# Stacked query and key terms: from a trip through memory to products with 0/1 matrices

### What does this kernel compute?

```python
ac = jnp.einsum('bihd,bjhd->bhij', q, k)
bd_full = jnp.einsum('bihd,phd->bhip', q, p)          # p: 255 relative positions
rel = jnp.arange(Ss)[:, None] - jnp.arange(Ss)[None, :] + (Ss - 1)
bd = bd_full[:, :, jnp.arange(Ss)[:, None], rel]      # row i is shifted by i
att = jax.nn.softmax((ac + bd) * scale, axis=-1)
attn_out = jnp.einsum('bhij,bjhd->bihd', att, v).reshape(Bs, Ss, Ds) @ wo
src = src + attn_out
...
h = jax.nn.relu(jnp.einsum('bsd,edh->bseh', x2, keys))
moe_out = jnp.einsum('bseh,ehd,bse->bsd', h, values, gate)
return src + moe_out
```

### What does the change do?

The relative layer's stack is now made on chip: TensorE multiplies the parts with 0/1 matrices (`selectors`, built once by GpSimd) into a bank, which puts each row where the stack has it, and ScalarE copies the bank to the stack, in four pieces per batch. The store and the load through memory are gone. The rows of the relative products have four buffers in place of two; the added two lie over the cross layer's value and output weights, which are no longer needed by then. The key blocks of the cross layer lie in the value weights' tiles in place of the stack and the shifted rows, and the zeroing of blocks becomes part of GpSimd's order. The stack has two buffers in place of three. The constants of the scheduler are others, and so is the order on each engine; among them the start of the staging of weights that it assumes (39.6 us in place of 25). `WARM_BEFORE` and `WARM_AFTER` are zero: the function for filler products issues none.

```diff
-STACKS = 3
+STACKS = 2
...
+WARM_BEFORE, WARM_AFTER = 0, 0
...
-HASTE = [-5000, 0, 0, -2000, -5000, 0, 5000, 2000, 5000, 0, 0, 0]
+HASTE = [-4231, -75, -184, -1667, -3196, 109, 4892, 7481, 3856, 86, 7534, 4092]
...
-            add("sp", "place", n, part, 1500, [("low", n, 0)] + ([("scores", n - 2, units(n) - 1)] if b >= 2 else []), moves=180, last=180)
+            add("sp", "place", n, part, 2400, [("low", n, 0), ("clear", 2 if layer else 0, 0)] + ([("scores", earlier(n, 2), units(n) - 1)] if b >= 2 else []), moves=180, last=180)
         if rel:
-            early = [("load", n - 2, 0)] if b >= 2 else []
-            add("sp", "store", n, 0, 1950, [("low", n, 0)] + early, moves=1460, last=360)
-            add("sp", "load", n, 0, 500, [("store", n, 0), ("scores", n - STACKS, units(n - STACKS) - 1) if b >= STACKS else ("scores", step(CROSS, B - 1), 3)], moves=1460)
+            free = [("scores", earlier(n, STACKS), 3), ("rel", earlier(n, STACKS), 7)] if b >= STACKS else []
+            for piece in range(4):
+                bank = shared if piece % 2 else 3
+                add("pe", "stack", n, piece, 520, [("low", n, 0), ("selectors", 0, 0)], takes=bank)
+                add("act", "stack_copy", n, piece, 500, [("stack", n, piece)] + free, frees=bank)
...
-                j = 4 * b + u
-                two, four = ((step(RELATIVE, (j - i) // 4), (j - i) % 4) for i in (2, 4))
+                four = step(RELATIVE, b - 1), u
                 for h in (2 * u, 2 * u + 1):
                     half = (n, h - 1) if h else (step(RELATIVE, b - 1), 7)
-                    add("pe", "rel", n, h, 220, [("load", n, 0), ("pos_load", 0, 0), ("rel_copy", *half)])
-                    add("act", "rel_copy", n, h, 480, [("rel", n, h), ("rel_store", *two)])
+                    add("pe", "rel", n, h, 220, [("stack_copy", n, u // 2), ("pos_load", 0, 0), ("rel_copy", *half)])
+                    add("act", "rel_copy", n, h, 480, [("rel", n, h), ("rel_store", *four)])
                 add("sp", "rel_store", n, u, 450, [("rel_copy", n, 2 * u + 1)], moves=1460)
                 add("sp", "rel_load", n, u, 450, [("rel_store", n, u), ("exp", *four)], moves=730)
 
...
+        relrows = [relrow[:, 0], relrow[:, 1]] + [weights[CROSS][:, 2 * i:2 * i + 2].rearrange("p w k d -> p (w k) d") for i in range(2)]
+        selectors = sb("selectors", [P, 2, 2, GROUPS, P], F16)
+
...
-        cross_keys = [per_block(bd[:].rearrange("p u h s -> p (u h s)").bitcast(F16), BLOCKS), per_block(stack[:, 0:2].rearrange("p n q u k s -> p (n q u k s)"), BLOCKS)]
+        cross_keys = [per_block(vals[i][:, E // 2:].rearrange("p e d -> p (e d)"), BLOCKS) for i in range(2)]
...
-                def store_parts(n):
-
-                    b = batch(n)
-                    if b >= 2:
-                        sp.wait_ge(stack_loaded[(b - 2) % STACKS], 16 * ((b - 2) // STACKS + 1))
-                    sp.wait_ge(qk_split, n + 1)
-                    q, k = qk_scratch[b % 2][0], qk_scratch[b % 2][1]
-                    sp.dma_start(k.rearrange("p (i j) w -> p i (j w)", i=2),
-                                 parts[:, n % SLOTS, 1].rearrange("p j w -> p (j w)").unsqueeze(1).to_broadcast([P, 2, 2 * KT * S])).then_inc(parts_stored[b % 2], 16)
-                    for j in range(2):
-                        sp.dma_start(q[:, j:TERMS:2], parts[:, n % SLOTS, 0]).then_inc(parts_stored[b % 2], 16)
-
-                def load_stack(n):
-
-                    b = batch(n)
-
-                    sp.wait_ge(scores_done, unit_index(n - STACKS + 1 if b >= STACKS else step(RAGGED, 0), 0))
-                    sp.wait_ge(parts_stored[b % 2], 48 * (b // 2 + 1))
-                    src = bass.AP(qk_scratch[b % 2], 0, [[D, P], [32 * TERMS * D, 2 * GROUPS], [1, D]])
-                    sp.dma_start(stack[:, b % STACKS].rearrange("p q u k s -> p (q u) (k s)"), src).then_inc(stack_loaded[b % STACKS], 16)
-
                 def store_rel(n, u):
                     b = batch(n)
                     sp.wait_ge(rel_copied, 8 * b + 2 * u + 2)
-                    sp.dma_start(rel_scratch[b, u].rearrange("h i r -> i h r"), relrow[:, u % 2]).then_inc(rel_stored[u], 16)
+                    sp.dma_start(rel_scratch[b, u].rearrange("h i r -> i h r"), relrows[u]).then_inc(rel_stored[u], 16)
 
...
+                def set_selectors():
+
+                    pool.wait_ge(ident_loaded, 16)
+                    nc.gpsimd.memset(selectors[:].rearrange("p i w r c -> p (i w r c)").bitcast(F32), 0.0).then_inc(selectors_zeroed, 1)
+                    pool.wait_ge(selectors_zeroed, 1)
+                    own = m["ident"].unsqueeze(2).to_broadcast([P, P, 2])
+                    for i in range(2):
+                        for part in range(2):
+                            terms = selectors[:, i, part].rearrange("p r (c u) -> p (r c) u", u=TERMS)
+                            nc.gpsimd.tensor_copy(terms[:, :, part::2] if i else terms[:, :, 2 * part:2 * part + 2], own).then_inc(selectors_set, 1)
+
...
+                def stack_terms(n, piece):
+
+                    i, t = divmod(piece, 2)
+                    pe.wait_ge(selectors_set, 4)
+                    pe.wait_ge(qk_split, n + 1)
+                    take(shared_bank(n) if t else 3, "stack")
+                    bank = banks[shared_bank(n) if t else 3]
+                    for r in range(GROUPS):
+                        for part in range(2):
+                            ins = nc.tensor.matmul(bank[:, r * S:(r + 1) * S], selectors[:, i, part, r], parts[:, n % SLOTS, i, part, t * S:(t + 1) * S], start=(part == 0), stop=(part == 1))
+                    ins.then_inc(stack_done, 1)
+
...
+                def stack_copy(n, piece):
+
+                    i, t = divmod(piece, 2)
+                    b = batch(n)
+                    if b >= STACKS:
+                        act.wait_ge(scores_done, unit_index(earlier(n, STACKS) + 1, 0))
+                        act.wait_ge(rel_done, 8 * (b - STACKS) + 8)
+                    act.wait_ge(stack_done, 4 * b + piece + 1)
+                    bank = banks[shared_bank(n) if t else 3]
+                    nc.scalar.activation(stack[:, b % STACKS, i, :, t, :], bank[:].rearrange("p (r s) -> p r s", r=GROUPS), ACT.Copy).then_inc(stack_copied, 1)
+
                 def rel_copy(n, h):
                     b, u, i = batch(n), h // 2, h % 2
                     act.wait_ge(rel_done, 8 * b + h + 1)
 
-                    if u >= 2:
-                        act.wait_ge(rel_stored[u - 2], 16 * (b + 1))
-                    else:
-                        wait(act, rel_stored[u + 2], 16 * b)
-                    nc.scalar.activation(relrow[:, u % 2, 2 * i:2 * i + 2, :], bF[:].rearrange("p (h r) -> p h r", h=2), ACT.Copy).then_inc(rel_copied, 1)
+                    if b:
+                        act.wait_ge(rel_stored[u], 16 * b)
+                    elif u >= 2:
+                        act.wait_ge(o_done, step(CROSS, B - 1) + 1)
+                    nc.scalar.activation(relrows[u][:, 2 * i:2 * i + 2, :], bF[:].rearrange("p (h r) -> p h r", h=2), ACT.Copy).then_inc(rel_copied, 1)
```

More of the change, by code:

```diff
@@ L50 @@
 COLS = ("cross_bq", "cross_bk", "ragged_bq", "ragged_bk", "ragged_g", "ragged_b", "ln1_g", "ln1_b", "ln2_g", "ln2_b")
-SEQUENCE = [(layer, b) for layer in (CROSS, RAGGED, RELATIVE) for b in range(B)]
+SEQUENCE = [(CROSS, 0), (CROSS, 1), (CROSS, 2), (CROSS, 3), (RAGGED, 0), (RAGGED, 1), (RAGGED, 2), (RAGGED, 3), (RELATIVE, 0), (RELATIVE, 1), (RELATIVE, 2), (RELATIVE, 3)]
 def step(layer, b):
@@ L73, in before, with earlier @@
     return step(kind(n) - 1, batch(n))
+def earlier(n, by):
+    return step(kind(n), batch(n) - by)
 def units(n):
@@ L120, in output_bank, with step_of @@
     return (5, 6)[i] if q > CHUNKS and q % 2 else (4, 7)[i]
+def step_of(k):
+    return next(n for n in range(STEPS) if k < unit_index(n + 1, 0))
 def last_in_bank(bank, k, *i):
     return max((j for j in range(k) if bank(j, *i) == bank(k, *i)), default=-1)
-HASTE = [-5000, 0, 0, -2000, -5000, 0, 5000, 2000, 5000, 0, 0, 0]
+HASTE = [-4231, -75, -184, -1667, -3196, 109, 4892, 7481, 3856, 86, 7534, 4092]
 EXPERTS = ("hidden", "hid_high", "hid_low", "outputs", "added")
 WEIGHTS = ("stage", "scale", "split_high", "split_low", "fetch", "scale_wq")
-STAGE_HASTE = dict.fromkeys(WEIGHTS, -60000)
@@ L134 @@
-PATIENCE, IDLE = 500, 10
-LATENCY = 170
```

(76 more changed lines are left out.)

10 lines of the change are left out of this document (5 added, 5 removed).

### Where does the old version spend its time?

One profiled execution on the slowest core, in us unless ns is written; L12 is line 12 of the kernel. 1 busy time (PEld: TensorE's weight loads), 2 busy tenths in 40 slices (PEclk: granted clock), 3 DMA queues, 4 the chain that ended last, 5 costly groups with the idle time before them and its releaser, 6 DMA issues.

```text
span 294.9 us, 5894 instructions; the slowest of 8 cores (283.4 to 294.9 us)
## 1 busy us (share of the span) xinstructions
PE 236.6 (80%) x1824; PEld 173.7 (59%) x1824; DVE 205.7 (70%) x661; ACT 153.1 (52%) x543; POOL 110.8 (38%) x160
## 2 busy tenths in 40 slices
PE   0569995999785959627787874899999999999994
PEld 0546662576573637305454431577777787888883
DVE  3346595777966784825465545667789999988886
ACT  1037983886482755427786657671357324222120
POOL 8243229754615777874521376571000010000000
PEclk9979999799999797965997555699999999999999
DMA  6933596000009657896788999750061000100001
GB/s 91 254 132 102 170 203 163 1 17 22 3 19 230 178 180 188 211 266 163 221 234 201 214 298 222 213 142 2 9 177 34 0 2 1 38 0 2 2 0 37
DMA packets 44573, 34.23 MB, mean 116 GB/s; under 512 B 3200, under 2 KB 43392, under 8 KB 44416
## 3 DMA queue, kind: packets, MB, share of 16 engines
q1 hardware_dynamic: 44112, 33.79, 43.6%
q10 hardware_dynamic: 432, 0.08, 0.2%
HBM read 21.28 MB, written 11.53 MB: 111 GB/s over the span
## 4 chain that ended last, share of the span: by engine, by line
PE 44%; DMA 21%; DVE 14%; SPq 6%; issue 6%; ACT 5%; POOL 3%; DVEq 0%; ACTq 0%
PE bank L886 13%; PE bank L907 10%; DMA rel_scratch<-rel_rows 7%; PE bank L726 6%; DMA rel_shifted<-rel_scratch 3%; DMA ctxT<-in_ctxT 3%; PE bank L813 3%; PE bank L839 3%; DVE t L1243 2%; DMA relative_weights<-in_relative_weights 2%; SPq L567 2%; PE bank L824 2%; PE bank L753 2%; DMA qk_stack<-qk_scratch 2%; DVE ctxT L1230 2%
## 5 line engine op out<-in xcount | busy, mean ns | idle before, releaser
L1243 DVE SCALAR_TENSOR_TENSOR t<-bank,gate,t 128x256 f32<-128x256 f32 x124 | 52.9, 476 | 5.0 <-PE bank L907 4.6
L907 PE MATMUL bank<-vals_hi,ctxT 128*128 128x256 f16 x256 | 48.1, 273 | 1.0 <-DVE t L1243 0.5
L1037 ACT ACTIVATE ctxT<-bank 128x512 f16<-128x512 f32 x32 | 19.1, 596 | 53.8 <-PE bank L907 35.0
L983 ACT ACTIVATE probs<-bank,neg_max 128x128 f32<-128x128 f32 x96 | 33.8, 369 | 12.6 <-DVE neg_max L1166 11.3
L646 POOL TENSOR_TENSOR var<-mean_var,eps 128x1 f32<-128x1 f32 x28 | 6.8, 242 | 76.1 <-DVE mean_var L1074 75.9
L907 PE MATMUL bank<-vals_lo,ctxT 128*128 128x256 f16 x128 | 34.9, 272 | 0.0
L813 PE MATMUL bank<-shape_constants,probs 128*128 128x128 f32 x160 | 28.0, 303 | 4.9 <-DVE probsT L1172 3.8
L972 ACT ACTIVATE rel_rows<-bank 128x512 f32<-128x512 f32 x32 | 19.0, 595 | 23.3 <-PE bank L787 12.4
L907 PEld LDWEIGHTS bank<-vals_hi,ctxT 128*128 128x128 f16 x256 | 25.1, 98 | 5.8 <-issue 2.2
L787 PE MATMUL bank<-pos_stack,qk_stack 64*128 64x256 f16 x64 | 15.6, 334 | 15.9 <-ACT rel_rows L972 14.8
L1163 DVE CUSTOM_DVE_ANT_0 rel_shifted<-bank,rel_shifted 128x128 f32<-128x128 f32 x64 | 14.8, 286 | 19.2 <-DMA rel_shifted<-rel_scratch 18.8
(11 more groups left out here) (144 smaller groups left out, 523.3 us busy)
## 6 DMA issues: line engine op xcount, KB each, us to landing
rel_scratch<-rel_rows SPq DMA_DIRECT2D x16, 512.0 KB, 5.3
rel_shifted<-rel_scratch SPq DMA_DIRECT2D x16, 256.0 KB, 4.7
keys_staged<-in_keys SPq DMA_DIRECT2D x24, 128.0 KB, 4.6
vals_staged<-in_values SPq DMA_DIRECT2D x12, 256.0 KB, 5.7
qk_stack<-qk_scratch SPq DMA_DIRECT2D x4, 512.0 KB, 6.4
cross_weights<-in_cross_weights SPq DMA_DIRECT2D x2, 512.0 KB, 10.7
ragged_weights<-in_ragged_weights SPq DMA_DIRECT2D x1, 1024.0 KB, 5.5
relative_weights<-in_relative_weights SPq DMA_DIRECT2D x2, 512.0 KB, 6.1
```

The lines of the kernel that those rows point to most:

```text
L907: ins = nc.tensor.matmul(banks[bank][:, t * D:(t + 1) * D], hT[q % 2][hp][:, j * width + t * P:j * width + (t + 1) * P], vals[vp][:, e, :] ...
L983: ins = nc.scalar.activation(pr[:, k % 2, i, :], banks[score_bank(k)][:, i * S:(i + 1) * S], ACT.Exp, bias=nmax[:, k % 2, i:i + 1], accum_ ...
L1037: nc.scalar.activation(hT[q % 2][0], banks[hidden_bank(q)][:], ACT.Relu).then_inc(h_hi, 1)
L1243: nc.vector.scalar_tensor_tensor(acc[:, b], part, own, acc[:, b], ALU.mult, ALU.add).then_inc(y_added, 1)
```

### How long did it take before?

| | |
|---|---|
| median of 3 runs | 294.42 us (292.63 to 306.69) |
| the profiled execution | 296.73 us |
| its span, slowest core | 294.9 us (cores: 283.4 to 294.9) |
| TensorE products busy | 236.6 us (80%) |
| VectorE busy | 205.7 us (70%) |
| ScalarE busy | 153.1 us (52%) |
| GpSimd busy | 110.8 us (38%) |
| HBM read, written | 21.28 MB, 11.53 MB |
| chain that ended last | TensorE 44%, DMA 21%, VectorE 14%, issue of SyncE 6% |

### Faster or slower?

Faster: a run takes 7.9% less time than it did.

The kernel after takes 271.7 us (270.6 to 274.9) against 295.6 us before in the same comparison: a ratio of 0.921, with a 95% interval of 0.909 to 0.933. Executions fall into a faster and a slower state; ratios here compare the faster runs alone, while medians and ranges in us are of all runs. The profiled execution took 270.67 us, its span is 268.9 us on the slowest core (262.4 to 268.9), 26.0 us less than before.

A forecast was written before the change was run, and what follows sets the result against it. Nearly full DMA engines bound the early relative layer, then expert products on TensorE to the end. 294.4 - 11 (trip) - 5 (row buffers) + 3.6 (added products) = 282, with some 2 us from lighter traffic 280 us; range 266 to 291.

The forecast's parts named there:

- What bounds the end: From 190 us expert products fill TensorE; the end moves with the first expert group's start plus TensorE work added behind it.
- The stack's trip: Relative layer: one store and load through memory, 12.3 us on the chain of waits, becomes a gain of about 11 us.
- The order: New order of the engines: possible losses without a size, set against the upside of shorter row transfers.
- Row buffers: Relative layer: four row buffers remove row copies' waits for row stores, 10.8 us in four waits, 5 us on the path.
- Added work: TensorE's 32 products per batch cost 1.8 us; those of batches 2 and 3 fall among expert products, costing 3.6 us.
- Lighter traffic: DMA: about 1 MB less traffic per batch through memory, giving some 2 us.
- The way to a slower kernel: Weights staged later come behind row trips, added copies delay ScalarE's exponentials, experts start no earlier: 301 us; chance of slower 0.06.

### Why the prediction came out on the right side, and where its sum was short

The prediction was 280 us with a range of 266 to 291; measured were 271.7 us. The direction held, and so did the view of what bounds the end; the gain was 23.9 us in place of 14.4, and the part that the scheduler's constants play was not foreseen.

The main cause of the measured outcome is the stack made on chip together with an order of the engines that uses it. All together the time falls by 8% (ratio 0.921). The new structure with the old constants gains 1% (0.993); the new constants with the stack through memory gain 1% (0.990, with the row buffers and key blocks of the kernel after) or lose 2% (1.018, with nothing else changed).

**What bounds the end.** It said that the experts fill TensorE to the end, so that the end moves with the first expert product. That is so: the first expert product came 31.8 us earlier (185.9 to 154.1 us) and the span became 26.0 us shorter; 5.8 us went back, as more relative work now stands behind the first expert product: 22 of the 64 relative products in place of 12, and 32 of the stack products (2.45 us).

**The stack's trip.** The prediction counted one trip through memory of 12.3 us on the chain of waits, less 1.1 us for the first piece on chip: a gain of about 11 us. For the first batch this was near: from the first high part to the first relative product it went from 13.0 to 3.8 us, 9.2 us. The trip that the chain shows is another one, that of the third batch: the 32 relative products of the first two batches had run by 154 us, and the next one started at 163.15 us, when the load had landed. The chain leads from there to the experts of the first two batches through TensorE's fixed order: the third batch's score products ran at 183.78 us, and only behind them the second batch's router products at 185.43 us. The second batch's own expert input was transposed at 180.1 us, so the chain does not say how much of the 12.3 us the experts lost. With the stack alone put back through memory, and the order made anew around it, the kernel took 289.7 us (ratio to before 0.990, against 0.921 with it on chip), so that the stack on chip with its order is worth 18 to 20 us. But 5.9 us of this lie ahead of the relative layer, where no trip takes place, and the constants had been chosen with the stack on chip; what the trips alone cost, no run separates. With the stack put back and the order left as it was, the kernel took 312.9 us, about 40 us more: TensorE stood at the load of every batch, 36.6 us in four waits.

**The order, the step that failed.** The prediction set the new order down as possible losses, against which it left the upside of lighter traffic. Measured: on the new structure, the old constants of the scheduler take 293.6 us, 22 us more; on the old structure, the new constants take 301.9 us. Of the 26.0 us by which the span became shorter, 7.7 lie where the sum had no term, ahead of the relative layer, which began at 97.0 us in place of 104.7 (96.5 and 104.6 by the medians of the eight cores). This part comes only with both halves of the change: the layer began at 112.2 us (108.2) on the new structure with the old constants, and at 114.9 us (106.4) on the old structure with the new ones. The structure with the old constants shortens the way from the first high part to the first expert product as much as with the new ones (58.5 and 57.1 us, against 81.2 before; 58.2, 56.4 and 76.5 by the medians), but against the kernel after it reaches the relative layer 15.2 us later (11.7 by the medians) and needs 6.9 us more behind the first expert product (8.0). The constants that were put back had been chosen for the other structure, and so are no neutral ones; the 22 us are what this pair of orders is apart, not what any order is worth.

**Row buffers.** Predicted 5 us; with two row buffers the kernel took 275.5 us, 3.8 us more, though the single runs of the two kernels overlap.

**Added work.** Predicted 1.8 us of TensorE per batch; the 128 products took 10.0 us in all, 2.5 us per batch. The prediction put the stacks of the last two batches, 3.6 us, among the expert products; 32 products, as many as one batch has, lay there, 2.45 us. The cost was more than paid elsewhere: TensorE's busy time fell from 236.6 to 232.2 us, as its granted clock rose from 0.52 to 0.72 in the middle (130 to 190 us) to 0.83 and more. The Trainium skill, "TensorE: Matmul & The Clock Gate", Part 1, says that the throttled clock is the default and that activity releases it. The trace agrees: 0.52 with 13.6 of 20 us of products before, 1.00 with 19.8 of 20 us in the same stretch after; of the two levels, 1.2 and 2.4 GHz, the first is nearly all at the lower and the second all at the higher.

**Lighter traffic.** Predicted some 2 us. HBM carried 4.2 MB less, and the wait for the shifted rows fell from 18.8 to 7.6 us; but the median landing of these rows was 3.4 us in the kernel after, and 3.4 us again with the stack's traffic put back and the order made anew (4.7 us before). How much the traffic by itself gave was not tried.

**The way to a slower kernel.** It was that weights staged later come behind the rows, and that more copies hold up ScalarE. The weights were not ready later: their last split began at 178.3 us in place of 199.3, and ScalarE's 7.0 us of added work did not stop the experts from starting earlier.

### What carries over to other kernels?

A change of layout between two products can go through TensorE with a 0/1 matrix; here it takes 3.8 us from the parts to the first product that uses them in place of 13.0 us, and it leaves TensorE busy and at its clock. Look for such a trip at every batch, not only where the chain of waits shows it: in a fixed order the trip of a later batch can stand ahead of the work of an earlier one. Where every engine has a fixed order, a shorter step may pay only when the order is made and tuned for it, as here: try the new structure with its own order before judging it, and the new order on the old structure to see that it is not the order alone.

### What did the runs show of the hardware?

TensorE's relative products took a median of 391 ns in the kernel with the stack through memory and the order made anew, where the granted clock was 0.69 and 0.59 in two stretches with 12 and 5 us of idle time, and 269 ns in the kernel after: an idle TensorE pays twice, for the wait and for the products behind it. That is how a kernel with 128 products more could show less busy time.
